# Sums by destination on TensorE in the last two stages, and one semaphore clear per part of the program

### Which function is being tuned?

```python
def _L1_gnn_ref(H, edge_index, edge_attr, W1, b1, W2, b2, gamma, beta):
    src, dst = (edge_index[0], edge_index[1])
    Hj = H[src]
    feat = jnp.concatenate([Hj, edge_attr], axis=-1)
    h = jax.nn.gelu(feat @ W1 + b1, approximate=False)
    m = h @ W2 + b2
    agg = jax.ops.segment_sum(m, dst, num_segments=H.shape[0])
    x = H + agg
    mu = jnp.mean(x, axis=-1, keepdims=True)
    var = jnp.mean((x - mu) ** 2, axis=-1, keepdims=True)
    return (x - mu) * jax.lax.rsqrt(var + EPS) * gamma + beta
...
x = _layernorm(x + _L0_gnn_ref(x, edge_index, ...), axis=-1)
x = _layernorm(x + _L1_gnn_ref(x, edge_index, edge_attr_3, ...), axis=-1)
```

### Which lines change?

The last part works with 128 successive edges along the partitions. Chunk by chunk, a matrix of equal `dst` keys is made on VectorE (`picks`) and TensorE multiplies the tile of `big` by it, which gives the sums already transposed. Runs that cross from one tile into later ones are finished in an extra chunk of 2 tiles of 98 rows, with 2 gathers and 2 scatters of its own. The part `running_sums` ("su_") is gone, and so is `fix_step` in the last part. The edge part gathers by the tiled indices, and the edge attributes are loaded in rows of 128 edges and turned by six transposes. A new class `Targets` makes keys, indices, counts and the crossing matrix in the tiled order, in the part that makes the attention weights of the first convolution; `SHARES` moves 24 of the record gathers from the part behind it (the running sums of that convolution) into it. The node's own rows are loaded in pieces of 512 B instead of 3584 B. In all parts the semaphores are cleared with one call instead of one call each.

```diff
-SHARES = (24, 126, 46)
+SHARES = (48, 102, 46)
...
-    ctx.callback(nc.clear_and_free_semaphores, [handle])
+    ctx.taken.append(handle)
     return handle
 
 
 def phase(nc):
 
     ctx = ExitStack()
+    ctx.taken = []
     ctx.callback(nc.all_engine_barrier, sem_only=True)
+    ctx.callback(nc.clear_and_free_semaphores, ctx.taken)
     return ctx
 
...
+class Targets:
...
+    def send_keys(self, act):
+        B, keys = self.B, self.B["d_keys"]
+        act.dma_start(keys[0:1].rearrange("(p t) -> p t", p=1), B["front"][:, :]).then_inc(self.keys_kept, 16)
+        act.dma_start(keys[1:EP + 1].rearrange("(p t) -> p t", t=T), B["dst_key"][:, :]).then_inc(self.keys_kept, 16)
+        act.dma_start(B["d_places"].rearrange("(p t) -> p t", t=T), B["orders"]["d"]["start"][:, :]).then_inc(self.places_kept, 16)
+        for dest, source in zip(self.starts_i, (B["starts_src"], B["starts_dst"])):
+            act.dma_start(dest[:, :, :], self.by_tiles(source[0:EP])).then_inc(self.starts_in, 16)
+        act.dma_start(B["d_fix_start"][0:TH, :], self.by_tiles(B["starts_dst"][0:EP])[:, :, P - 1],
+                      allow_slow_non_contiguous=True).then_inc(self.ends_in, 16)
+        act.wait_ge(self.keys_kept, 32)
+        act.dma_start(self.last[:, :], self.by_tiles(keys[1:EP + 1])[:, :, P - 1], allow_slow_non_contiguous=True)\
+           .then_inc(self.last_up, 16)
+        act.dma_start(self.first[:, :], self.by_tiles(keys[1:EP + 1])[:, :, 0], allow_slow_non_contiguous=True)\
+           .then_inc(self.ends_in, 16)
+        act.dma_start(self.by_tile[2][:, :, :], self.by_tiles(keys[1:EP + 1])).then_inc(self.keys_in, 16)
+        act.dma_start(self.by_tile[3][:, :, :], self.by_tiles(keys[0:EP])).then_inc(self.keys_in, 16)
+        act.wait_ge(self.places_kept, 16)
+        act.dma_start(self.start[:, :], self.by_tiles(B["d_places"])[:, :, P - 1], allow_slow_non_contiguous=True)\
+           .then_inc(self.ends_in, 16)
+        act.wait_ge(self.last_up, 16)
+        act.dma_start(B["d_tile_last"].rearrange("(a p) -> p a", p=TH), self.last[:, :],
+                      allow_slow_non_contiguous=True).then_inc(self.last_kept, 16)
+        act.wait_ge(self.spread, 1)
+        act.dma_start(B["d_counts"].rearrange("(p t) -> p t", t=T), self.count[:, :]).then_inc(self.counts_kept, 16)
+        act.wait_ge(self.last_kept, 16)
+        act.dma_start(self.last_row[:, :], B["d_tile_last"].rearrange("(a t) -> a t", a=1).to_broadcast([TH, T]))\
+           .then_inc(self.last_in, 16)
+
+    def send_counts(self, act):
+        B = self.B
+        act.wait_ge(self.counts_kept, 16)
+        act.dma_start(self.by_tile[4][:, :, :], self.by_tiles(B["d_counts"])).then_inc(self.keys_in, 16)
+        act.wait_ge(self.over_up, 2)
+        act.dma_start(B["d_fix_count"][0:TH, :], self.by_tiles(B["d_counts"])[:, :, P - 1],
+                      allow_slow_non_contiguous=True).then_inc(self.counts_in, 16)
+        act.dma_start(B["d_over_tiles"], self.over[:, :, :]).then_inc(self.over_kept, 16)
+        act.wait_ge(self.counts_in, 16)
+        act.wait_ge(self.over_kept, 16)
+
+    def counts(self, dve):
+        nc, B, v, q = self.nc, self.B, self.nc.vector, self.B["orders"]["d"]
+        fin = self.fin = Finished(dve, self.own)
+        count = B["coef"]
+        v.tensor_tensor_scan(count[:, ::-1], q["next"][:, ::-1], B["ex"][:, ::-1], 0.0, ALU.mult, ALU.add).then_inc(self.counted, 1)
+        dve.wait_ge(self.from_later, 1)
+        fin.after(v.scalar_tensor_tensor(out=count[:, :], in0=q["fix"][:, :], scalar=B["ps"][4][:, 0:1], in1=count[:, :],
+                                         op0=ALU.mult, op1=ALU.add))
+        propagate(dve, nc, B, "d", fin, count[:, :], self.count, B["ai2_s"], self.sent, self.came, 1, 5)
+        dve.sem_inc(self.spread, 1)
+
+    def crossed(self, dve):
+        nc, B, v, fin = self.nc, self.B, self.nc.vector, self.fin
+        dve.wait_ge(self.starts_in, 32)
+        v.tensor_copy(self.by_tile[0][:, :, :], self.starts_i[0][:, :, :])
+        v.tensor_copy(self.by_tile[1][:, :, :], self.starts_i[1][:, :, :]).then_inc(self.floats_up, 1)
+        v.memset(B["d_fix_count"][:, :], 0.0).then_inc(self.over_up, 1)
+        dve.wait_ge(self.ends_in, 16 * 3)
+        dve.wait_ge(self.last_up, 16)
+        fin.after(v.tensor_tensor(self.owns[:, :], self.start[:, :], self.place[:, :], ALU.is_ge))
+        fin.after(v.scalar_tensor_tensor(out=self.out[:, :], in0=self.last[:, :], scalar=-float(PAD_KEY), in1=self.owns[:, :],
+                                         op0=ALU.add, op1=ALU.mult))
+        v.tensor_scalar(B["d_fix_out"][0:TH, :], self.out[:, :], float(PAD_KEY), None, ALU.add)
+        dve.wait_ge(self.last_in, 16)
+        for a in range(FIXED):
+            ins = v.scalar_tensor_tensor(out=self.over[:, a, :], in0=self.last_row[:, :], scalar=self.first[:, a:a + 1],
+                                         in1=self.earlier[:, a, :], op0=ALU.is_equal, op1=ALU.mult)
+        ins.then_inc(self.over_up, 1)
+        dve.wait_ge(self.turned, 1)
+        ps = B["ps"]
+        v.tensor_copy(B["src_start_t"][:, :], ps[5][:, 0:T])
+        v.tensor_copy(B["dst_start_t"][:, :], ps[5][:, T:2 * T])
+        v.tensor_copy(B["d_count"][:, 0:T], ps[7][:, 0:T])
+        fin.after(v.tensor_copy(B["d_key_t"][:, :], ps[6][:, 0:T]))
+        fin.after(v.tensor_tensor(self.heads[:, :], B["d_key_t"][:, :], ps[6][:, T:2 * T], ALU.not_equal))
+        fin.after(v.scalar_tensor_tensor(out=self.heads[:, :], in0=B["d_key_t"][:, :], scalar=-float(PAD_KEY),
+                                         in1=self.heads[:, :], op0=ALU.add, op1=ALU.mult))
+        fin.after(v.tensor_scalar(B["d_scatter"][:, :], self.heads[:, :], float(PAD_KEY), None, ALU.add))
+
+    def tensor_counts(self, pe):
+        nc, B, q = self.nc, self.B, self.B["orders"]["d"]
+        pe.wait_ge(self.counted, 1)
+        nc.tensor.matmul(B["ps"][4][:, 0:1], q["from_later"][:, :], B["coef"][:, 0:1], start=True, stop=True)\
+          .then_inc(self.from_later, 1)
+        propagate_pe(pe, nc, B, "d", B["ai2_s"], self.sent, self.came, 1, 5)
+
+    def tensor_turn(self, pe):
+        pe.wait_ge(self.floats_up, 1)
+        pe.wait_ge(self.keys_in, 48)
+        for n, (bank, first) in enumerate(((5, 0), (5, T), (6, 0), (6, T), (7, 0))):
+            for a in range(FIXED):
+                ins = self.nc.tensor.transpose(self.B["ps"][bank][:, first + a * TH:first + a * TH + TH], self.by_tile[n][:, a, :],
+                                               self.B["ident"][0:TH, 0:TH])
         ins.then_inc(self.turned, 1)
...
-            ins = self.nc.vector.tensor_scalar(self.pick[slot][:, g, :], self.keys[slot][:, g * P:g * P + P],
-                                               self.B["s_key_t"][:, at], self.B["coef"][:, at], ALU.is_equal, ALU.mult)
+            out, keys = self.pick[slot][:, g, :], self.keys[slot][:, g * P:g * P + P]
+            if self.coef is not None:
+                ins = self.nc.vector.tensor_scalar(out, keys, self.key_t[:, at], self.coef[:, at], ALU.is_equal, ALU.mult)
+            else:
+                ins = self.nc.vector.tensor_scalar(out, keys, self.key_t[:, at], None, ALU.is_equal)
...
-            gp.wait_ge(cleared, 1)
             for t in range(T):
                 if t >= G:
                     gp.wait_ge(big_in[t % G], 16 * (t // G))
                 gp.indirect_dma_start(out=big[:, t, 0:D], out_offset=None, in_=B["mixed_m"],
-                                      in_offset=bass.IndirectOffsetOnAxis(ap=B["src_start_i"][:, t:t + 1], axis=0))\
+                                      in_offset=bass.IndirectOffsetOnAxis(ap=B["src_start_t"][:, t:t + 1], axis=0))\
                   .then_inc(big_in[t % G], 16)
 
...
-    running_sums(nc, B, "d", None, "su_")
     with phase(nc) as ctx:
...
                 if second:
-                    dve.wait_ge(fixed, c)
+                    n = tiles(c - 1)
+                    count = B["d_count"][:, bass.ds(c * G - G, G)] if n == G else B["d_fix_count"]
                     dve.wait_ge(product, c)
-                    for g, o in enumerate(bank_rows(ps, 2)):
+                    for g, o in enumerate(bank_rows(ps, 2)[0:n]):
                         ins = vec.scalar_tensor_tensor(out=z[other][:, g, :], in0=rows_["mb2"][:, :],
-                                                       scalar=full[other][:, g, 129:130], in1=o, op0=ALU.mult, op1=ALU.add)
+                                                       scalar=count[:, g:g + 1], in1=o,
+                                                       op0=ALU.mult, op1=ALU.add)
...
-                if newest:
-                    wait(dve, turned, c - 1)
-                    for g in range(G):
-                        ins = fix_step(nc, B, "d", full[slot][:, g, :], c * G + g, extra)
-                    ins.then_inc(fixed, 1)
+                if newest and tiles(c) == G:
+                    runs.picks(dve, c, pair, slot)
...
+                if newest and tiles(c) != G:
```

(146 more changed lines are left out.)

65 lines of the change are left out of this document (37 added, 28 removed).

### What does the profiler show before the change?

How to read it: one execution, slowest core, us unless ns; L and a number is a source line. 1 busy time by engine, 2 the same in 40 slices (tenths; PEclk the granted TensorE clock), 3 DMA queues, 4 the chain that set the end, 5 groups by cost and what they waited for, 6 DMA issues and landing times. The chain is left out here.

```text
span 3704.9 us, 40353 instructions
## 1 busy us (share of the span) xinstructions
PE 1344.4 (36%) x4314; PEld 798.9 (22%) x4314; DVE 2839.6 (77%) x13000; ACT 1808.6 (49%) x7178; POOL 2344.5 (63%) x2412
## 2 busy tenths in 40 slices
PE   0011220002553545555510354677772441222221
PEld 0000000001223532222200122455551110222220
DVE  7875673735996977999969798587884888777775
ACT  0001222302882226888850487488884882355553
POOL 7765763766775527777740577377775771477776
PEclk9997555556777877777755677788885555555555
DMA  2213331024544633444411444344442441333331
GB/s 59 64 49 95 128 121 27 1 75 140 157 142 139 194 117 113 130 131 130 131 38 82 160 155 133 107 147 146 146 131 91 156 156 36 58 77 73 73 73 47
DMA packets 210231, 391.48 MB, mean 106 GB/s; under 512 B 52155, under 2 KB 133233, under 8 KB 208318
## 3 DMA queue, kind: packets, MB, share of 16 engines
q1 hardware_dynamic: 130270, 241.94, 18.8%
q0 software_dynamic: 77952, 140.46, 16.4%
q10 hardware_dynamic: 1888, 7.89, 0.6%
HBM read 216.57 MB, written 176.55 MB: 106 GB/s over the span
## 5 line engine op out<-in xcount | busy, mean ns | idle before, releaser
L1383 POOL DMA_INDIRECT big<-sums,s_dstart_i x392 | 374.9, 956 | 267.6 <-issue 135.9
L2519 POOL DMA_INDIRECT v_y<-mixed,dst_start_i x196 | 188.2, 960 | 156.7 <-POOLq L970 91.4
L2212 POOL DMA_INDIRECT out_rows<-g_result,s_scatter x196 | 206.9, 1056 | 91.7 <-issue 56.5
L906 POOL DMA_INDIRECT gd_ring<-in_x,dst_gather x196 | 185.7, 948 | 99.1 <-issue 55.2
L2212 POOL DMA_INDIRECT out_rows<-v_result,d_scatter x196 | 196.2, 1001 | 77.0 <-issue 57.3
L1318 POOL DMA_INDIRECT back<-record,edge_of x196 | 190.1, 970 | 84.7 <-issue 55.2
L2254 POOL DMA_INDIRECT big<-mixed_m,src_start_i x196 | 187.2, 955 | 74.4 <-issue 59.4
L612 POOL DMA_INDIRECT big<-in_x,src_gather x196 | 190.8, 973 | 67.5 <-issue 61.2
L1072 POOL DMA_INDIRECT big<-hidden,src_start_i x196 | 187.7, 958 | 66.9 <-issue 58.5
L1075 POOL DMA_INDIRECT aj<-hidden_aj,dst_start_i x196 | 188.1, 960 | 59.7 <-issue 59.1
L1841 ACT ACTIVATE zn_below<-psum 125x512 f32<-125x512 f32 (+1 forms) x108 | 49.0, 526 | 348.1 <-PE psum L1894 343.8
(11 more groups left out here) (601 smaller groups left out, 6776.0 us busy)
## 6 DMA issues: line engine op xcount, KB each, us to landing
sums<-big SPq DMA_DIRECT2D x14, 1848.0 KB, 5.9
zc_x<-in_x SPq DMA_DIRECT2D x38, 625.0 KB
out_rows<-zc_result SPq DMA_DIRECT2D x38, 625.0 KB
zn_x<-in_x SPq DMA_DIRECT2D x36, 625.0 KB
out_rows<-zn_result SPq DMA_DIRECT2D x36, 625.0 KB
hidden<-h_hid SPq DMA_DIRECT2D x28, 462.0 KB
x_dst<-gd_ring SPq DMA_DIRECT2D x28, 448.0 KB, 2.5
hr_keys<-sorted_keys SPq DMA_DIRECT2D x28, 448.0 KB
```

Source lines behind the costliest of these rows:

```text
L906: gp.indirect_dma_start(out=ring[:, t % RING, :], out_offset=None, in_=B["x"], in_offset=bass.IndirectOffsetOnAxis(ap=B["dst_gather"][:, t ...
L1383: gp.indirect_dma_start(out=big[:, t, :], out_offset=None, in_=B["sums"][layer], in_offset=bass.IndirectOffsetOnAxis(ap=B["s_dstart_i"][:, ...
L2212: gp.indirect_dma_start(out=B["out"], out_offset=bass.IndirectOffsetOnAxis(ap=B[name][:, t:t + 1], axis=0), in_=result[c % 2][:, g, :], in ...
L2519: gp.indirect_dma_start(out=ys[c % 2][:, g, :], out_offset=None, in_=B["mixed"], in_offset=bass.IndirectOffsetOnAxis(ap=B["dst_start_i"][: ...
```

### How fast was the old version?

| What | Value |
|---|---|
| median of 3 runs | 3712.22 us |
| the profiled execution | 3706.64 us, span 3704.9 us |
| mean granted TensorE clock | 0.682 of full speed |
| VectorE, GpSimd busy | 77%, 63% of the span |
| `running_sums` between the edge part and the last part | 3094.6 to 3163.8 us |
| last part | 3163.8 us to the end, its last scatter issued at 3690.1 us |
| semaphore clears on GpSimd, by part in order of line | 64, 41, 19, 30, 31, 8, 46, 8, 27, 51, 25, 32: 382 in all |

### What was predicted before the run?

GpSimd's indirect DMAs were taken to set the last part's pace. From 3712 us, 69 for running sums and 51 for clears go and 12 come in the last part: 3604 us expected, within 3584 to 3624.

### Faster or slower?

New time over old: 0.975, so faster.

The changed kernel takes 3620.49 us (median of 3 runs, 3615.79 to 3622.92) against 3712.22 us: a ratio of 0.975, with a 95% interval of 0.9728 to 0.9772. That is 91.7 us less, inside the stated range of 3584 to 3624 us and 16 us above its centre.

The account below looks back on a forecast made before the run.

Parts of the forecast that it names:

- The running sums: Part ahead of the last part: 69.2 us in which VectorE works alone and everything else waits, all of it to go.
- The clears: Semaphore clears between barriers at the parts' ends: about 366 of 382 go, 0.14 us each, 51 us, all on the path.
- GpSimd kept its pace: Last part: GpSimd's 196 gathers and 196 scatters take 384 of 541 us, nearly all of it with issue between them.
- the exchanged work: Last part: key comparison for fix step and product for transpose change little; VectorE is busy 399 us, TensorE 143 us.
- The way to a slower kernel: Last part: neighbouring rows and 512 B pieces stretch 396 indirect DMAs by 0.32 us, 127 us, giving 3731 us; slower: chance 0.02.
- The extra chunk: Last part: four more indirect DMAs (5 us), one more pipeline pass and a somewhat slower start, +12 us together.
- The step that failed: Layer 0 attention weights and running sums: 24 moved record gathers cost 30 us in either, new preparation hides behind them; they cancel.

### Why was the prediction right, and why 16 us too low?

**The main cause.** Work during which all but one engine stood still is gone: the part of running sums on VectorE, and the chains of semaphore clears on GpSimd at the end of each part. Leaving out only the running sums ahead of the last part (the result then lacks these sums) made the kernel before 68.6 us faster, and clearing the semaphores with one call per part, with nothing else changed, made it 49.4 us faster. Together that is 118 us. What the change adds takes 26 us of it back, and 91.7 us remain.

**The running sums were worth their length.** The prediction took 69.2 us, the length of a part in which VectorE alone was busy. Measured alone: 68.6 us, with the part behind it at 541.8 us where it had 541.1.

**The clears were worth their number.** The prediction took 366 of the 382 clears at 0.14 us, 51 us, as all on the path. Measured alone: 49.4 us. They stood between two barriers, on one queue, where no engine had other work.

**GpSimd kept its pace in the last part.** The prediction let its indirect DMAs set the time there and put the exchanged work on VectorE and TensorE at nothing. In 400 us of steady state both kernels issued 310 of them. The way to a slower kernel that it named, rows of 512 B and neighbouring destinations that stretch each gather and scatter by 0.32 us, came in part and did not slow the part: a packet of GpSimd's queue took 0.23 us on average in these 400 us instead of 0.17, and the DMA share rose from 0.34 to 0.52, but the issue of a gather went only from 960 to 967 ns and that of a scatter from 1001 to 1014 ns. In the last part of the changed kernel, the gaps before GpSimd's indirect DMAs that nothing but the issue of the next one ended add up to 104 us, and those that a landing ended to 16 us. The Trainium skill (DMA: Bandwidth & Descriptors, Specifications) puts the smallest transfer for full rate at 512 B. The trace does not contradict it, but it is no test of it: the neighbouring rows, the 512 B pieces and the keys' broadcast came together, and GpSimd and not the DMA engines set the pace.

**The extra chunk cost what was forecast.** The prediction gave the last part 12 us more. With one clear per part in both, the running sums and the last part take 605.9 us in the old kernel; less 68.8 us for the running sums that is 537.1 us, and the changed kernel has 549.9 us: 12.8 us more. The chain of the new start, from the kernel after (start, duration, engine, line, then idle time and what ended it):

```profile
3071.69 2.02 SPq L1627 DMA_DIRECT2D vr_keys<-d_keys  x2
...
3076.42 1.51 DVE L1642 TENSOR_SCALAR s_space<-vr_keys,place 128x128 f32<-128x128 f32 x7 [4.46 <-DMA vr_keys<-d_keys]
```

and its end:

```profile
3605.51 0.98 POOL L2354 DMA_INDIRECT out_rows<-v_result,d_scatter  x1 [0.30 <-DMA out_rows<-v_result,d_scatter]
3608.75 0.99 POOL L1689 DMA_INDIRECT out_rows<-v_result,d_fix_out  x1 [2.25 <-issue]
3610.04 0.98 POOL L1689 DMA_INDIRECT out_rows<-v_result,d_fix_out  x1 [0.31 <-issue]
```

The keys hold the first comparison up by 4.5 us, and the first scatter leaves 56.8 us after the part's start instead of 53.1. Two gathers more are issued on the way, and two scatters more behind the last ordinary one, 4.5 us with the wait ahead of them. The later start (3.7 us), the two gathers (2.5 us) and this end are 10.7 of the 12.8 us.

**The step that failed: moving 24 record gathers was not neutral.** The prediction held that 24 of these indirect gathers cost 30 us in either of the two parts, since GpSimd is the longer engine in both, and that the new preparation of keys, counts and indices hides behind them. The first half of the reason was right, and the sum was wrong: the two parts took 218.3 us, against 203.2 us in the old kernel with one clear per part. The prediction has 0 for these 15 us. About 9 us of them are GpSimd's own drain (an instruction of its queue that stands at the end of each part). It is short behind 24 gathers (2.0 us) and behind 126 (1.4 us), and long behind 48 (4.0 us) and 102 (8.4 us). With the old split put back in the changed kernel the two parts took 207.0 us and the kernel 3608.8 us beside 3709.6 us for the kernel before (ratio 0.9732, 0.9719 to 0.9745). The prediction had counted the gathers and what lies between them, not what the queue does when they are over.

The other 6 us lie at the start of the attention weights. In the kernel after, GpSimd waits there for its own gathers to land, 8.4 us in all at the seventh, eighth and ninth gather, where the old kernel with one clear per part waited 2.2 us. Two of the three (time, duration, then idle time and its end):

```profile
589.43 1.17 POOL L1455 DMA_INDIRECT back<-record,edge_of  x1 [4.14 <-DMA back<-record,edge_of]
594.17 1.14 POOL L1455 DMA_INDIRECT back<-record,edge_of  x1 [3.57 <-DMA back<-record,edge_of]
```

The kernel before waited 0.64 and 1.74 us there, at the sixth and seventh:

```profile
598.75 1.19 POOL L1318 DMA_INDIRECT back<-record,edge_of  x1 [0.64 <-DMA back<-record,edge_of]
601.68 0.94 POOL L1318 DMA_INDIRECT back<-record,edge_of  x1 [1.74 <-DMA back<-record,edge_of]
```

The new preparation sends its transfers in these microseconds from ScalarE's queue. So its work does hide behind the gathers, and its transfers probably do not: the gathers pass through the same DMA engines. That these transfers are the cause was read from their place in time, not tried by taking them away. With the same transfers the waits were 4.8 us in all with the old split put back and 9.2 us with 36 and 114 gathers, so this term is not a fixed one.

**The sum afterwards.** 3712.2 - 68.6 - 49.4 + 12.8 + 15.1 = 3622.1 us, against 3620.5 us measured. What is left over is small and of both signs: the second node rows took 492.3 us in the changed kernel, 491.1 us with the old split of the gathers put back and 488.4 us with a split half way between, against 486.5 us in the old kernel with one clear per part, while the two parts that store sums, one in each attention convolution, became 2.6 us shorter each. Neither was explained.

### What carries over to other kernels?

A stretch between two barriers in which one engine works and all others wait was worth its whole length here, however cheap each instruction in it looked: taking out most of 382 clears of 0.14 us gained 49 us, not much less than a stage of 69 us. When, as here, work on GpSimd's DMA queue is moved between parts to balance them, look at the drain at the end of each part too, and at the transfers beside it, and not only at the time of the instructions moved. The extra chunk at the end of this four-deep pipeline cost its own issues and a later start, 12.8 us of 550.

### What did the hardware show that was not expected?

GpSimd's drain behind indirect gathers that have all landed is not free. In parts with record gathers it took 2.0 us behind 24 of them, 3.0 behind 36, 3.8 behind 46, 4.0 behind 48 and 8.4 behind 102, which is 0.082 to 0.084 us for each. Behind 114 it took 0.38 us and behind 126 it took 1.36 us, which is again 0.082 us apart for each, counted from about 110. Behind the 196 row gathers of the first part it took 6.9 us, which fits the same count (86 beyond 110, 0.08 us each):

```profile
L513 POOLq DRAIN  x2: 158/3540/6922, 263.9 to 291.1; - x2
```

So the drain looks like work that the queue does once for each gather since the last drain, with about 110 of them dealt with earlier once more are issued. That is a reading of these lengths; no run looks inside the queue. The count is not the whole rule: at the end of the second node rows the drain took 4.6 us, at the end of the launch 7.9 us, and behind 392 gathers of two kinds 8.1 us, and a count that starts again at every 110 gives none of these. When those about 110 are dealt with does not show in the spacing of the gathers, and why the number is 110 stays open.

A clear of a range of semaphores took 0.38 us for 64 and 0.09 us for 9. One at a time, with the drain ahead of each, they took 0.14 us apiece.
